# Second attention of a two-layer gated block: matmul steps and exponentials in pairs, four probability buffers

## What was changed

The scores of two chunks are formed one after the other, then the first unit of the pair, then the weighted values of the two chunks before, then all other units of both steps. ScalarE takes two exponentials one after the other and then serves the units of both steps. `prob` has four tiles instead of two, so an exponential waits for the weighted step four before it. `psS` still has two halves, `psR` three banks. The unit "rows" was formed behind the weighted values of its step; it is now formed ahead of those of its pair. VectorE's and GpSimd's programs are as before.

```diff
--- before.py
+++ after.py
@@ -1152,7 +1152,7 @@
         own_pair = sp.sb("own_pair", [P, QW])
         kst = [sp.sb(f"kst{u}", [SR + MR, NPAIR, S], BF16) for u in range(2)]
         val = [sp.sb(f"val{u}", [P, NCH, NG, VW]) for u in range(2)]
-        prob = [sp.sb(f"prob{u}", [P, QW]) for u in range(2)]
+        prob = [sp.sb(f"prob{u}", [P, QW]) for u in range(4)]
         zeros, warm = sp.sb("zeros", [P, KT]), sp.sb("warm", [P, 1])
 
 
@@ -1420,40 +1420,48 @@
                                                 identb[0:PW, 0:PW], start=True, stop=True)
                     last.then_inc(s_full, 1)
 
-                for j in range(NCH):
+                def scores(j):
                     g, n = NCH * b + j, min(P, S - P * j)
+                    if isinstance(b, int) and b == 0 and j == 0:
+                        pe.wait_ge(s_ones, 32)
+                    if j == 0:
+                        pe.wait_ge(s_qs, b + 1)
+                        the_unit(b - 1, "rows").read(pe)
+                    if has(b, 1, B) or j >= 2:
+                        pe.wait_ge(s_exp, g - 1)
+                    for p in range(NPAIR):
+                        last = nc.tensor.matmul(psS[0:n, j % 2, p // 4, PW * (p % 4):PW * (p % 4) + PW],
+                                                kst[u][:, p, P * j:P * j + n], qst[u][:, PW * p:PW * p + PW],
+                                                start=True, stop=True)
+                    last.then_inc(s_S, 1)
+
+                def weighted(j):
+
+                    jj, uu = (j, u) if j >= 0 else (NCH + j, w)
+                    n = min(P, S - P * jj)
+                    pe.wait_ge(s_exp, NCH * b + j + 1)
+                    if jj == 0:
+                        the_unit(b - 1, "values", 5).read(pe)
+                        if has(b, 1, B):
+                            pe.wait_ge(s_ou, b)
+                    for G in range(NG):
+                        r, s = G % 4, G // 4
+                        last = nc.tensor.matmul(psO[32 * r:32 * r + VW, GW * s:GW * s + GW],
+                                                val[uu][0:n, jj, G, :], prob[jj % 4][0:n, GW * G:GW * G + GW],
+                                                start=(jj == 0 and s == 0), stop=(jj == NCH - 1),
+                                                skip_group_check=True)
+                    last.then_inc(s_PV, 1)
+
+                for j in range(0, NCH, 2):
                     if has(b, 0, B - 1):
-                        if isinstance(b, int) and b == 0 and j == 0:
-                            pe.wait_ge(s_ones, 32)
-                        if j == 0:
-                            pe.wait_ge(s_qs, b + 1)
-                            the_unit(b - 1, "rows").read(pe)
-                        if has(b, 1, B) or j >= 2:
-                            pe.wait_ge(s_exp, g - 1)
-                        for p in range(NPAIR):
-                            last = nc.tensor.matmul(psS[0:n, j % 2, p // 4, PW * (p % 4):PW * (p % 4) + PW],
-                                                    kst[u][:, p, P * j:P * j + n], qst[u][:, PW * p:PW * p + PW],
-                                                    start=True, stop=True)
-                        last.then_inc(s_S, 1)
-                    waiting = list(units[j])
-                    if j < 10 and waiting:
+                        scores(j)
+                        scores(j + 1)
+                    waiting = units[j] + units[j + 1]
+                    if waiting:
                         form(waiting.pop(0))
                     if (j > 0 and has(b, 0, B - 1)) or (j == 0 and has(b, 1, B)):
-
-                        jj, uu = (j - 1, u) if j else (NCH - 1, w)
-                        n = min(P, S - P * jj)
-                        pe.wait_ge(s_exp, g)
-                        if jj == 0:
-                            the_unit(b - 1, "values", 5).read(pe)
-                            if has(b, 1, B):
-                                pe.wait_ge(s_ou, b)
-                        for G in range(NG):
-                            r, s = G % 4, G // 4
-                            last = nc.tensor.matmul(psO[32 * r:32 * r + VW, GW * s:GW * s + GW],
-                                                    val[uu][0:n, jj, G, :], prob[jj % 2][0:n, GW * G:GW * G + GW],
-                                                    start=(jj == 0 and s == 0), stop=(jj == NCH - 1),
-                                                    skip_group_check=True)
-                        last.then_inc(s_PV, 1)
+                        weighted(j - 2)
+                        weighted(j - 1)
                     for unit in waiting:
                         form(unit)
             steps(pe, body, queries)
@@ -1484,16 +1492,19 @@
                 if isinstance(b, int) and b == 0:
                     store_queries()
                 units = units_of(b)
-                for j in range(NCH):
-                    g = NCH * b + j
+                def exponentials(j):
+                    g, n = NCH * b + j, min(P, S - P * j)
+                    act.wait_ge(s_S, g + 1)
+                    if has(b, 1, B) or j >= 4:
+                        act.wait_ge(s_PV, g - 3)
+                    nc.scalar.activation(prob[j % 4][0:n, :].rearrange("p (a q) -> p a q", a=2),
+                                         psS[0:n, j % 2, :, 0:QW // 2], ACT.Exp).then_inc(s_exp, 1)
+
+                for j in range(0, NCH, 2):
                     if has(b, 0, B - 1):
-                        act.wait_ge(s_S, g + 1)
-                        if has(b, 1, B) or j >= 2:
-                            act.wait_ge(s_PV, g - 1)
-                        n = min(P, S - P * j)
-                        nc.scalar.activation(prob[j % 2][0:n, :].rearrange("p (a q) -> p a q", a=2),
-                                             psS[0:n, j % 2, :, 0:QW // 2], ACT.Exp).then_inc(s_exp, 1)
-                    for unit in units[j]:
+                        exponentials(j)
+                        exponentials(j + 1)
+                    for unit in units[j] + units[j + 1]:
                         idx = unit.idx
                         if unit.kind == "keys":
                             unit.full(act)
```

## The computation

```python
q = _split_heads(query_modal @ Wq.T + bq)       # 32 batches, 16 heads, 56 queries, 8 wide
k = _split_heads(key_value_modal @ Wk.T + bk)   # 1500 keys
v = _split_heads(key_value_modal @ Wv.T + bv)
scores = jnp.einsum('bhnd,bhmd->bhnm', q, k) * scale
attn = jax.nn.softmax(scores, axis=-1)
x = jnp.einsum('bhnm,bhmd->bhnd', attn, v)
x = x.transpose(0, 2, 1, 3).reshape(query_modal.shape)
return x @ Wo.T + bo
```

## The kernel as it stood

| | |
|---|---|
| median of 3 runs | 1639.17 us (1636.5 to 1640.53) |
| the profiled execution's own time | 1622.65 us |
| its span | 1620.9 us |
| mean granted clock of TensorE, share of full speed | 0.906 |
| TensorE matmul busy | 1225.3 us (76%) |
| VectorE busy | 1045.3 us (64%) |
| ScalarE busy | 624.1 us (39%) |
| GpSimd busy | 443.1 us (27%) |
| reduction of the maxima, VectorE, 768 of them | 481.0 us |
| exponentials, ScalarE, 384 of them | 352.0 us |
| copies of `psO` to `sums`, VectorE, first and last start | 552.5 and 1430.0 us |

### Profiler output for the unedited kernel

The page is one execution under the profiler, slowest core; times in us unless marked ns, Lnnn a source line. Parts: engine busy times, 40 slices in busy tenths (PEclk is TensorE's granted clock), DMA queues, the critical chain, the costliest instruction groups (busy, mean ns, idle before and its releaser), DMA issues. The chain is left out here.

```text
span 1620.9 us, 37949 instructions
## 1 busy us (share of the span) xinstructions
PE 1225.3 (76%) x13564; PEld 792.8 (49%) x13565; DVE 1045.3 (64%) x2296; ACT 624.1 (39%) x1003; POOL 443.1 (27%) x365
## 2 busy tenths in 40 slices
PE   3788871297043997998899989989898999954873
PEld 2455551164021554555555555555555555642652
DVE  4465552111464885888888888888888878866333
ACT  2111110143020553555555555545555555541331
POOL 0000004300740422423324233232423324002662
PEclk9999985599566998999999999999999999966997
DMA  4788932343177698678777787877778777402113
GB/s 135 218 261 264 294 92 85 104 123 116 38 185 189 143 231 163 141 147 165 147 158 151 152 157 152 164 147 154 149 148 163 152 158 149 65 25 81 38 38 87
DMA packets 278587, 232.25 MB, mean 143 GB/s; under 512 B 64583, under 2 KB 263891, under 8 KB 278412
## 3 DMA queue, kind: packets, MB, share of 16 engines
q1 hardware_dynamic: 273436, 222.01, 59.8%
q0 software_dynamic: 4288, 7.29, 1.7%
q10 hardware_dynamic: 816, 2.36, 0.4%
HBM read 178.97 MB, written 53.05 MB: 143 GB/s over the span
## 5 line engine op out<-in xcount | busy, mean ns | idle before, releaser
L1588 DVE TENSOR_REDUCE at_mx<-at_psR 112x1 f32<-112x500 f32 x768 | 481.0, 672 | 38.8 <-PE at_psR L1399 38.8
L1494 ACT ACTIVATE at_prob<-at_psS 128x896 f32<-128x896 f32 (+1 forms) x384 | 352.0, 917 | 176.7 <-PE at_psS L1434 172.6
L1399 PE MATMUL at_psR<-at_kst,at_qmx 96*112 96x500 bf16 x768 | 274.9, 399 | 18.3 <-DVE at_mx L1588 8.3
L1649 POOL TENSOR_TENSOR at_kparts<-at_krest,at_zeros 128x500 bf16<-128x500 f32 x95 | 129.2, 1360 | 358.0 <-DVE at_krest L1574 358.0
L1434 PE MATMUL at_psS<-at_qst,at_kst 120*128 120x112 bf16 (+1 forms) x3072 | 217.9, 214 | 8.5 <-DVE at_qst L1603 7.9
L1452 PE MATMUL at_psO<-at_prob,at_val 128*17 128x112 f32 x6144 | 222.7, 263 | 0.6 <-ACT at_prob L1494 0.5
L1434 PEld LDWEIGHTS at_psS<-at_qst,at_kst 120*128 120x128 bf16 (+1 forms) x3072 | 187.4, 102 | 57.4 <-issue 31.0
L1452 PEld LDWEIGHTS at_psO<-at_prob,at_val 128*17 128x17 f32 x6144 | 124.9, 97 | 122.0 <-issue 102.3
L1511 ACT COPY at_val<-at_psR 128x256 f32<-128x256 f32 (+2 forms) x224 | 73.2, 341 | 244.8 <-PE at_psR L1405 244.8
L1391 PE MATMUL at_psR<-at_ctxT,at_wkT 128*128 128x500 f32 x192 | 108.4, 650 | 46.9 <-DMA at_ctxT<-in_ctxT 35.3
L1405 PE MATMUL at_psR<-at_wvT,at_ctxT 128*128 128x128 f32 (+1 forms) x768 | 126.9, 288 | 18.7 <-DVE at_mx L1588 11.0
(11 more groups left out here) (280 smaller groups left out, 1475.2 us busy)
## 6 DMA issues: line engine op xcount, KB each, us to landing
k_parts<-at_kparts SPq DMA_DIRECT2D x288, 125.0 KB
at_kst<-k_parts SPq DMA_DIRECT2D x96, 375.0 KB, 6.7
va_side<-in_ctx SPq DMA_DIRECT2D x32, 768.0 KB, 7.3
va_ctxT<-in_ctxT SPq DMA_DIRECT2D x16, 1500.0 KB, 10.2
at_ctxT<-in_ctxT SPq DMA_DIRECT2D x32, 750.0 KB, 5.0
at_kst<-k_parts SPq DMA_DIRECT2D x96, 250.0 KB, 7.4
at_kst<-k_parts SPq DMA_DIRECT2D x96, 125.0 KB, 8.2
ff_w<-in_L_w SPq DMA_DIRECT2D x32, 256.0 KB, 2.7
```

The costliest lines, as they stand in the source:

```text
L1399: last = nc.tensor.matmul(R[0:PW, 0:KT], qmx[w][:, PW * p:PW * p + PW], kst[w][0:SR, p, KT * i:KT * i + KT], start=True, stop=True)
L1494: nc.scalar.activation(prob[j % 2][0:n, :].rearrange("p (a q) -> p a q", a=2), psS[0:n, j % 2, :, 0:QW // 2], ACT.Exp).then_inc(s_exp, 1)
L1588: v.reduce_max(mx[:, i, p:p + 1], R[0:PW, 0:KT], axis=AX_X).then_inc(freed, 1)
L1649: nc.gpsimd.tensor_tensor(kparts[:, idx, 1, :], krest[:, idx, :], zeros[:], ALU.add).then_inc(s_mid[idx], 1)
```

## On the chip

New time over old: 1.0784, so slower.

The median of four runs of the changed kernel was 1764.99 us (1762.05 to 1767.18), beside 1637.84 us (1629.96 to 1640.53) for the kernel before: a ratio of 1.0784, 95% interval 1.0741 to 1.0826.

What follows compares the result with a forecast made beforehand. TensorE and VectorE, coupled by three PSUM banks, were taken to bound the kernel. 2.3 + 0.9 - 0.3 = 2.9 us a batch over 31 batches gave 90 us, 1639 + 90 = 1729 us; predicted 1728, range 1675 to 1765.

Steps and rivals of the forecast that it cites:

- Neither engine has much room to spare, and ScalarE isn't the limit: In a steady batch of 28.56 us TensorE is busy 25.99, VectorE 24.02 and ScalarE, not the limit, 15.52.
- VectorE loses 2.3 us a batch because two score groups and two weighted groups now stand together: In pairs rich in maxima VectorE idles 1.0 us against 0.36 before; 0.6 to 1.0 more for each of three pairs.
- The last weighted step comes 0.9 us later: At the change of batches that group stands behind one more score and one more weighted group, delaying VectorE 0.9 us.
- 0.3 us a batch comes back from shorter waits for exponentials: TensorE's waits for exponentials, 6.3 us in 21 batches, are all that looser coupling to ScalarE can give back.
- The chain from the last maximum to the next scores is as long as before, and no term is added for it: At the change of batches, the chain from last maximum to next batch's first scores keeps its length; no size given.

## Review

### Why the prediction was right about the direction and wrong about the size

**Outcome and cause.** Slower was right; 1728 us was forecast (its sum gives 1729) and 1764.99 us measured, at the very edge of the range of 1675 to 1765. The loss was 127 us, where 89 were forecast and the upper end of the range stood for 126. The loss has two parts of about the same size. In the paired order VectorE waits more for TensorE, which makes a batch 2.75 us longer at full clock (28.18 to 30.93 us; 2.4 us against the mean batch of before, 28.60). And TensorE's new idle stretches take its clock from 2.4 down to 1.2 GHz twice a batch, which costs 3.1 us more (34.05 to 34.22 us). With seven matmuls that do nothing useful put into those stretches, the paired kernel took 1692.05 us, 73 us less, with batches of 31.03 us at a clock of 1.00. That it came near the range at all is partly luck: the cost of the order alone, 62 us in that kernel against 1629.62 us of before, was smaller than the 89 forecast, and the clock, which the forecast left out, was added to it.

**Neither engine has much room to spare, and ScalarE isn't the limit.** Right: VectorE's waits grew by 2.9 us and the batch by 2.75. Four probability buffers in the old order gave 1631.63 us against 1630.24, a ratio of 1.000 (0.9979 to 1.0022).

**VectorE loses 2.3 us a batch because two score groups and two weighted groups now stand together.** Right, and measured at 2.1 us: its waits for maxima went from 1.2 to 3.3 us a batch. With pairs in steps 2 to 9 alone they were 3.3 us too, and the full-clock batch took 30.14 us. Three PSUM banks hold at most three maxima of 0.62 us each for VectorE, and fewer once VectorE has worked on while TensorE goes through its groups. That all but bridged one score group and one weighted group of 0.6 us each (0.18 us of idle); it doesn't bridge two of each, 0.96 + 0.96 us with one maximum between (0.61 and 0.56 us of idle). No kernel with more banks was run, so the part that the number of banks plays is argued from these waits and not shown.

**The last weighted step comes 0.9 us later.** Right, and measured at 0.8 us: VectorE's wait for it went from 2.2 to 3.0 us at full clock. With pairs at the change of batches alone the shortest batch took 28.84 us in place of 28.18, and the mean one 29.58 in place of 28.60. In the mean of 21 batches of before the wait was 2.35 us, which makes the delay 0.65.

**0.3 us a batch comes back from shorter waits for exponentials.** Wrong, but small: the four buffers in the old order gave nothing, and in the paired order TensorE's weight loads waited 1.1 us a batch for exponentials at full clock (2.2 us in two batches), not 0.3.

**The chain from the last maximum to the next scores is as long as before, and no term is added for it.** Here lies the failed step: the forecast put at nothing what TensorE's new waits do to its own clock. The chain is as long, 2.62 us from its first operation to the next scores in both kernels, but less of TensorE's work stands beside it: TensorE's wait for the transpose of the maxima rose from 0.3 to 1.5 us. The forecast counted TensorE's idle time as free, since VectorE sets the pace, and took every duration at the full clock of the trace of before. But in the microsecond from 1019 to 1020 us TensorE did nothing, and from 1022 us on the granted clock was 0.50; two score groups then took 1.55 us in place of 0.96, and the keys 2.00 in place of 1.06. The other dip stands behind the waits around the sums and the maxima. The term that was missing is 3.1 us a batch, as large as the whole 2.9 us that were forecast.

The Trainium skill, in "TensorE: Matmul & The Clock Gate", section "A second HAM failure mode: psum-queue depth-cycling", describes a kernel in which short idle times between matmul groups are enough to make the clock swing between its two levels. This trace agrees: no single wait of TensorE for another engine was over 1.5 us in a steady batch, and the clock swung twice in each.

**The parts don't add up to the whole, and the clock is why.** Pairs in the middle alone cost 71 us (1701.73 against 1630.24), pairs at the change of batches alone 21 us (1650.89), all pairs 127 us (against 1637.84). At full clock the batches do add up, 1.96 + 0.66 = 2.6 us against 2.75. What is left is half clock. The middle pairs alone lost 31.21 - 30.14 = 1.1 us a batch to it; with the pairs at the change four of 23 batches had dips, which kept TensorE busy 0.2 us a batch longer in the mean; all pairs lost 3.1 us. It goes with the time in which TensorE isn't busy. In the mean full-clock batch that was 2.6 us in the kernel before, 3.9 with the pairs at the change, 4.0 with the middle pairs, 5.3 in the steadiest one with all pairs, and 2.0 with the seven filling matmuls, which had no dips again. But 3.9 and 4.0 us lie close together and their losses don't, so the amount alone doesn't decide it.

**Left open.** The seven filling matmuls went into four waits at once, so which of them brings each dip on was not separated. The 1.5 us before the transpose was not taken away alone. Nor are the waits all that it takes: three batches of the paired kernel, from 625 to 719 us, ran at a clock of 1.00 throughout, and in the last of them TensorE's waits were the same one by one (1.5, 1.2, 0.8, 0.6, 0.5 and 0.2 us) as in the batches at 0.90. What set the dips going after 719 us isn't known.

### What to carry to other kernels

When two engines are coupled by a short ring of buffers, put the producer's other work between the items in pieces smaller than what the ring holds; here a ring of three maxima of 0.62 us bridged two groups of 0.6 us but for 0.18 us, and left 1.2 us of idle with four. Idle time of TensorE that costs nothing at full clock can still cost its clock, and then the same matmuls take up to twice as long (2.00 us in place of 1.06 here), so look at the granted clock of single microseconds behind every new wait before you call it free. If the waits can't be removed, a few wide matmuls in them are a cheap test of this; keep them few, as 51 small ones brought a stop of their own and seven wide ones didn't.

### What the runs showed of the hardware

- Adding work made a kernel faster: seven float32 matmuls of 256 columns a batch brought 1764.99 us down to 1692.05 us, at a steady clock of 1.00 in place of 0.90.
- The same places filled with 51 small matmuls a batch took 1893.7 us. Once in each turn of the loop of two batches TensorE stood still for about 9 to 10 us, and the packets of the instruction queue went from 26 to 144. The batches without that stretch took about 31.06 us, as with the seven wide ones. The Trainium skill, in "Runtime: NRT & Kernel Launch", section "Instruction fetch mechanics", says that a jump to code that is no longer held has to fetch it by DMA before work goes on; the packets and the stop once a turn agree with it.
- The dips came in a fixed rhythm, two a batch, in the steady batches of the paired kernel from 719 us on, while the three batches just before them with the same order (32.14, 31.05 and 30.93 us) had none.
